# Attention scores on four 64 by 64 array tiles, two heads at a time, in an unrolled two-layer kernel

**Trace summary.** The page is one execution under the profiler, slowest core; times in us unless marked ns, Lnnn a source line. Parts: engine busy times, 40 slices in busy tenths (PEclk is TensorE's granted clock), DMA queues, the critical chain, the costliest instruction groups (busy, mean ns, idle before and its releaser), DMA issues.

```text
span 556.4 us, 16294 instructions
## 1 busy us (share of the span) xinstructions
PE 479.2 (86%) x6070; PEld 286.7 (52%) x6070; DVE 383.2 (69%) x1060; ACT 298.3 (54%) x525; POOL 232.2 (42%) x365
## 2 busy tenths in 40 slices
PE   7577476999888998898879897989899998999886
PEld 4365253455445554554345555555555554555464
DVE  5674547687688877977398859886788576666222
ACT  3312502756674658465464766567756684555621
POOL 2224645625552666175434654365445413202010
PEclk9799877789999999998899999999999999999899
DMA  4200460370027013600244014501260053010000
GB/s 134 77 19 1 122 100 4 104 117 26 27 89 114 28 28 105 116 27 4 73 102 80 21 46 116 88 26 27 98 106 3 26 135 70 4 27 3 3 26 19
DMA packets 40780, 32.54 MB, mean 58 GB/s; under 512 B 7157, under 2 KB 39414, under 8 KB 40702
## 3 DMA queue, kind: packets, MB, share of 16 engines
q1 hardware_dynamic: 36782, 29.18, 22.9%
q10 hardware_dynamic: 3920, 2.31, 2.0%
HBM read 19.43 MB, written 11.56 MB: 56 GB/s over the span
## 4 chain that ended last, share of the span: by engine, by line
PE 54%; DVE 13%; issue 12%; POOL 6%; ACT 6%; DMA 4%; SPq 3%; ACTq 1%; POOLq 0%; DVEq 0%
PE pv_bank L857 12%; PE row_bank L828 10%; PE col_bank L843 8%; PE end L779 5%; DVE row_max L1131 4%; PE front L779 3%; SPq L350 3%; PE front L773 2%; PE front L940 2%; PE front L944 2%; PE row_bank L816 2%; PE end L869 2%; PE col_bank L816 2%; DMA q_stack<-max_rows 1%; ACT k_stack L649 1%
## 5 line engine op out<-in xcount | busy, mean ns | idle before, releaser
L1131 DVE TENSOR_REDUCE row_max<-row_bank 128x1 f32<-128x384 f32 (+3 forms) x448 | 183.6, 454 | 87.7 <-PE row_bank L816 86.9
L690 ACT ACTIVATE probs<-col_bank 128x512 f32<-128x512 f32 x288 | 169.2, 595 | 114.1 <-PE col_bank L816 110.3
L828 PE MATMUL row_bank<-k_stack,q_stack 96*64 96x512 bf16 (+7 forms) x1024 | 118.4, 302 | 19.3 <-DVE row_max L1131 18.3
L843 PE MATMUL col_bank<-q_stack,k_stack 102*64 102x512 bf16 (+7 forms) x1024 | 113.8, 292 | 5.4 <-DMA q_stack<-max_rows 3.7
L857 PE MATMUL pv_bank<-probs,v_aug 128*32 128x256 f32 (+3 forms) x1536 | 91.9, 336 | 0.0
L828 PEld LDWEIGHTS row_bank<-k_stack,q_stack 96*64 96x64 bf16 x1024 | 40.5, 110 | 99.0 <-DVE row_max L1131 47.9
L816 PE MATMUL row_bank<-mask_row,identb 128*64 128x128 bf16 (+1 forms) x576 | 63.9, 218 | 1.3 <-issue 1.3
L816 PE MATMUL col_bank<-mask_col,identb 128*64 128x128 bf16 (+1 forms) x576 | 63.1, 216 | 0.0
L843 PEld LDWEIGHTS col_bank<-q_stack,k_stack 102*64 102x64 bf16 x1024 | 44.8, 111 | 25.3 <-issue 7.8
L857 PEld LDWEIGHTS pv_bank<-probs,v_aug 128*32 128x32 f32 x1536 | 32.7, 109 | 27.4 <-issue 19.9
L479 POOL TENSOR_TENSOR rstd<-var_eps,neg_half 128x4 f32<-128x4 f32 x32 | 35.2, 1101 | 19.8 <-DVE var_eps L992 15.7
(11 more groups left out here) (162 smaller groups left out, 750.3 us busy)
## 6 DMA issues: line engine op xcount, KB each, us to landing
k_stack<-k_parts SPq DMA_DIRECT2D x14, 384.0 KB, 6.9
q_parts<-qk_part SPq DMA_DIRECT2D x8, 384.0 KB, 2.9
q_stack<-q_parts SPq DMA_DIRECT2D x16, 192.0 KB
k_parts<-qk_part SPq DMA_DIRECT2D x7, 384.0 KB, 2.7
mod<-mod_rows SPq DMA_DIRECT2D x8, 320.0 KB, 3.4
x_in<-in_L_attn_x SPq DMA_DIRECT2D x8, 256.0 KB, 2.9
q_stack<-q_parts SPq DMA_DIRECT2D x16, 128.0 KB
q_stack<-max_rows SPq DMA_DIRECT2D x128, 3.0 KB
```

The source lines that it names most:

```text
L690: nc.scalar.activation(probs[:, g % 2, k], col_bank[(g + k) % 2][:, :], ACT.Exp)\
L828: pe.matmul(dst[HP * half:HP * (half + 1), c0:c0 + size], q_stack[0:KA, q, t, HP * i:HP * (i + 1)], k_stack[0:KA, q, 2 * t + half, 0:size] ...
L843: pe.matmul(dst[HP * half:HP * (half + 1), c0:c0 + size], k_stack[0:KB, q, 2 * t + half, HP * i:HP * (i + 1)], q_stack[0:KB, q, t, HP * i: ...
L1131: op = nc.vector.tensor_reduce(dst[:, pair, i:i + 1], src[:, c0:c0 + HP * (i + 1)], AX_X, ALU.max)
```

**Timings so far.**

| | before |
|---|---|
| median of 3 runs | 562.9 us (561.71 to 567.2) |
| profiled execution | 558.25 us, span 556.4 us |
| TensorE busy | 479.2 us (86%), 6070 matmuls |
| VectorE busy | 383.2 us (69%) |
| ScalarE busy | 298.3 us (54%) |
| GpSimd busy | 232.2 us (42%) |
| mean granted TensorE clock | 0.955 |

**Reference program.**

```python
q = split_heads(x @ Wq.T)          # 16 heads of 8 channels
k = split_heads(x @ Wk.T)
v = split_heads(x @ Wv.T)
sim = jnp.einsum('bhid,bhjd->bhij', q, k) / math.sqrt(hd)
sim = jnp.where(causal_mask, neg, sim)
sim_max = jnp.max(sim, axis=-1, keepdims=True)
exp_sim = jnp.exp(sim - sim_max)
denom = jnp.sum(exp_sim, axis=-1, keepdims=True) + jnp.exp(denom_bias)
attn = exp_sim / denom
out = jnp.einsum('bhij,bhjd->bhid', attn, v)
```

**Patch.**

- The stacked keys of each head lie on 64 partitions of their own (48 rows of parts, 3 of -1), and so do the queries: no zeros, half the array of keys, and no zero fill of it at the start (two ScalarE instructions).
- A score matmul contracts over 48 (51) rows in a 64 by 64 tile. Row scores of the two heads use the tiles (rows 0-63, columns 0-63) and (64-127, 64-127), column scores the tiles (0-63, 64-127) and (64-127, 0-63); so the heads' column scores, their probabilities and the values change halves. The masks are matmuls over 64 rows in the same tiles.
- Where a slot has both a row and a column unit, both are issued ahead of both masks.
- The loop is unrolled.

```diff
-KA = 2 * HALF
-KB = KA + 2 * PARTS
+KB = HALF + PARTS
 NEG = -1.0e30
...
-        k_stack = sb("k_stack", [P, 2, H, L], BF16)
+        k_stack = sb("k_stack", [P, 2, H // 2, L], BF16)
...
             for half in range(2):
-                eng.dma_start(by_half(k_stack[HALF * half:HALF * (half + 1), q], half),
+                eng.dma_start(k_stack[HP * half:HP * half + HALF, q],
                               k_dram[q].rearrange("j d (t s) l -> s (j d) t l", s=2)[half])
...
-            first, end = DEPTH - 2, NB - 1
-            end -= (end - first) % 2
-            for i in range(-1, first):
-                body(i, i % 2)
-            with eng.Fori(first, end - 1, 2) as i:
-                body(i, first % 2)
-                body(i + 1, (first + 1) % 2)
-            for i in range(end, NB + DEPTH - 2):
+            for i in range(-1, NB + DEPTH - 2):
                 body(i, i % 2)
...
-            sp.wait_ge(s["k_zero"], 3)
+            sp.wait_ge(s["neg_filled"], 1)
             for q in range(2):
                 for half in range(2):
-                    load(by_half(k_stack[KA + PARTS * half:KA + PARTS * (half + 1), q], half),
+                    load(k_stack[HP * half + HALF:HP * half + KB, q],
                          neg_one[:, :].unsqueeze(1).broadcast_to([PARTS, H // 2, L]), "ones_loaded")
-            sp.wait_ge(s["pool_const"], 6)
+            sp.wait_ge(s["pool_const"], 8)
...
-                        row = HALF * half
+                        row = HP * half
...
-                        load(q_stack[KA + PARTS * half:KA + PARTS * (half + 1), q, 2 * g + pair, :],
+                        load(q_stack[HP * half + HALF:HP * half + KB, q, 2 * g + pair, :],
...
-            nc.gpsimd.affine_select(mask_row[:, :, :], mask_row[:, :, :], [[0, 2], [-1, HP]], ALU.is_ge, NEG,
-                                    base=0, channel_multiplier=1).then_inc(s["pool_const"], 1)
-            nc.gpsimd.affine_select(mask_col[:, :, :], mask_col[:, :, :], [[0, 2], [1, HP]], ALU.is_ge, NEG,
-                                    base=0, channel_multiplier=-1).then_inc(s["pool_const"], 1)
+            for half in range(2):
+                pool.wait_ge(s["pool_const"], 2 * (half + 1))
+                rows = slice(HP * half, HP * (half + 1))
+                nc.gpsimd.affine_select(mask_row[rows, :, :], mask_row[rows, :, :], [[0, 2], [-1, HP]], ALU.is_ge,
+                                        NEG, base=0, channel_multiplier=1).then_inc(s["pool_const"], 1)
+                nc.gpsimd.affine_select(mask_col[rows, :, :], mask_col[rows, :, :], [[0, 2], [1, HP]], ALU.is_ge,
+                                        NEG, base=0, channel_multiplier=-1).then_inc(s["pool_const"], 1)
+            pool.wait_ge(s["pool_const"], 6)
             nc.gpsimd.memset(neg_half[:, :], -0.5).then_inc(s["pool_const"], 1)
             nc.gpsimd.memset(max_wide[:, :], 0.0).then_inc(s["pool_const"], 1)
-            nc.gpsimd.memset(neg_one[:, :], -1.0).then_inc(s["k_zero"], 1)
-            pool.wait_ge(s["pool_const"], 6)
+            nc.gpsimd.memset(neg_one[:, :], -1.0).then_inc(s["neg_filled"], 1)
+            pool.wait_ge(s["pool_const"], 8)
...
-            act.wait_ge(s["pool_const"], 6)
-            for q in range(2):
-                nc.scalar.activation(k_stack[:, q].rearrange("p h l -> p (h l)").bitcast(F32),
-                                     neg_half[:, 0:1].broadcast_to([P, H * L // 2]), ACT.Copy, scale=0.0)\
-                    .then_inc(s["k_zero"], 1)
...
-                        rows = slice(HP * half, HP * (half + 1))
+                        rows = slice(HP * (1 - half), HP * (2 - half))
...
-            def mask(dst, places, m, done):
+            def mask(dst, places, m, swap, done):
                 first, step = places[0], places[-1] - places[0]
                 for half in range(2):
-                    out = blocks(dst[HP * half:HP * (half + 1), :])[:, first:first + step + 1:max(step, 1)]
-                    mm = pe.matmul(out, identb[:, 0:HP], m[:, 0:len(places), :], start=False, stop=True,
+                    rows, at = slice(HP * half, HP * (half + 1)), HP * (half ^ swap)
+                    out = blocks(dst[at:at + HP, :])[:, first:first + step + 1:max(step, 1)]
+                    mm = pe.matmul(out, identb[rows, rows], m[rows, 0:len(places), :], start=False, stop=True,
                                    skip_group_check=True)
                 mm.then_inc(s[done], 1)
 
-            def row_unit(b, q, g, k):
+            def row_scores(b, q, g, k):
 
                 G = NG * b + g
+                if g == 0 and k == 0:
+                    if isinstance(b, int) and b == 0:
+                        pe.wait_ge(s["ones_loaded"], 16 * 4)
+                    pe.wait_ge(s["q_stacks"], 16 * 2 * PARTS * (b + 1))
+                    pe.wait_ge(s["k_stacks"], 16 * 2 * (b + 1))
                 pe.wait_ge(s["row_read"], floor0(NU * G + k - 1))
                 dst = row_bank[(g + k) % 2]
                 for n, (pair, i, c0) in enumerate(ROW_UNITS[k]):
                     for half in range(2):
-                        t, size = 2 * g + pair, HP * (i + 1)
-                        pe.matmul(dst[HP * half:HP * (half + 1), c0:c0 + size],
-                                  q_stack[0:KA, q, t, HP * i:HP * (i + 1)], k_stack[0:KA, q, 2 * t + half, 0:size],
+                        t, size, row = 2 * g + pair, HP * (i + 1), HP * half
+                        pe.matmul(dst[row:row + HP, c0:c0 + size],
+                                  q_stack[row:row + HALF, q, t, HP * i:HP * (i + 1)],
+                                  k_stack[row:row + HALF, q, t, 0:size],
                                   start=(n == 0), stop=False, skip_group_check=True)
-                mask(dst, [c0 // HP + i for _, i, c0 in ROW_UNITS[k]], mask_row, "row_ready")
-
-            def col_unit(b, q, g, k):
+
+            def row_mask(g, k):
+                mask(row_bank[(g + k) % 2], [c0 // HP + i for _, i, c0 in ROW_UNITS[k]], mask_row, 0, "row_ready")
+
+            def col_scores(b, q, g, k):
 
                 G = NG * b + g
                 if k == 0:
@@ -839,11 +836,21 @@
                 dst = col_bank[(g + k) % 2]
                 for n, (pair, i, c0) in enumerate(COL_UNITS[k]):
                     for half in range(2):
-                        t, size = 2 * g + pair, L - HP * i
-                        pe.matmul(dst[HP * half:HP * (half + 1), c0:c0 + size],
-                                  k_stack[0:KB, q, 2 * t + half, HP * i:HP * (i + 1)], q_stack[0:KB, q, t, HP * i:L],
+                        t, size, row = 2 * g + pair, L - HP * i, HP * half
+                        pe.matmul(dst[HP - row:2 * HP - row, c0:c0 + size],
+                                  k_stack[row:row + KB, q, t, HP * i:HP * (i + 1)], q_stack[row:row + KB, q, t, HP * i:L],
                                   start=(n == 0), stop=False, skip_group_check=True)
-                mask(dst, [c0 // HP for _, i, c0 in COL_UNITS[k]], mask_col, "col_ready")
+
+            def col_mask(g, k):
+                mask(col_bank[(g + k) % 2], [c0 // HP for _, i, c0 in COL_UNITS[k]], mask_col, 1, "col_ready")
+
+            def beside(b, T, start, shift):
+
+                for later in (0, shift):
+                    g, k = group_at(T - PERIOD * later, start)
+                    if k is not None and k < NU and (not isinstance(b, int) or 0 <= b + later < NB):
+                        return g, k
+                return None, None
 
             def weigh(b, q, h, burst):
 
@@ -877,15 +884,16 @@
                     busy(BUSY_LAST[T], row_bank[0])
                 g, k = group_at(T, T_ROW)
                 if k is not None and k < NU:
-                    if T == T_ROW and isinstance(b, int) and b == 0:
-                        pe.wait_ge(s["ones_loaded"], 16 * 4)
-                    if T == T_ROW:
-                        pe.wait_ge(s["q_stacks"], 16 * 2 * PARTS * (b + 1))
-                        pe.wait_ge(s["k_stacks"], 16 * 2 * (b + 1))
-                    row_unit(b, q, g, k)
+                    row_scores(b, q, g, k)
+                    if beside(b, T, T_COL, -1)[0] is None:
+                        row_mask(g, k)
                 g, k = group_at(T, T_COL)
                 if k is not None and k < NU:
-                    col_unit(b, q, g, k)
+                    col_scores(b, q, g, k)
+                    row_g, row_k = beside(b, T, T_ROW, 1)
+                    if row_g is not None:
+                        row_mask(row_g, row_k)
+                    col_mask(g, k)
...
-                            mm = pe.matmul(end[HP * half:HP * (half + 1), HP * i:HP * (i + 1)],
+                            mm = pe.matmul(end[HP * (1 - half):HP * (2 - half), HP * i:HP * (i + 1)],
...
```

(10 more changed lines are left out.)

**Predicted.** TensorE was taken to set the pace, with VectorE's unchanged load limiting the gain. From 562.9 us, 31 for the tiles and 5 for the start came off, unrolling counted 0: about 527 us, range 503 to 552.

**Outcome.** The edit saved 2.4% of the run time.

| | before | after |
|---|---|---|
| median | 562.31 us (6 runs, 559.64 to 567.2) | 548.42 us (6 runs, 544.57 to 553.03) |
| ratio, 95% interval | | 0.9758 (0.972 to 0.9795) |
| profiled execution, span | 558.25 us, 556.4 us | 553.03 us, 551.2 us |
| TensorE busy | 479.2 us (86%) | 457.8 us (83%) |
| VectorE busy | 383.2 us (69%) | 385.4 us (70%) |

The kernel became 2.4% faster, 13.9 us by the medians, where 36 us were forecast. The profiled execution of after is the slowest of its six, so its lines serve for shape and its time does not, and every ratio goes by the runs within 1.5% of their kernel's fastest.

A forecast was written before the change was run, and what follows sets the result against it.

The forecast's parts named there:

- The tiles overlap: In each slot on TensorE, row and column scores in four 64 by 64 tiles stream together: 0.57 to about 0.32 us.
- 31 us credited to the tiles: Over 288 slots, at most 72 us of TensorE time saved; about 45%, or 31 us, credited as on the path.
- VectorE behind TensorE: In steady stretches VectorE's load is unchanged, so a 60 us stretch can't shrink below about 48 us.
- Unrolling at 0 us: In the middle steps, unrolling removes register work and costs instruction traffic: 0 us net.
- 5 us for the zero fills at the start: At the start, two key stack zero fills, 7.13 us on the chain, go; other loads then pace, so 5 us credited.
- The way to slower: Tiles don't overlap and the row mask waits behind column scores, 0.25 us later in 288 slots: about 582 us; chance 0.06.

**Why the direction was right and the size wrong.**

**What moved the time.** Of the 13.9 us that the whole change saved, the unrolling alone accounts for about 11: the kernel with the old tiles and the loop written out took 549.7 us against 560.9, where the whole change took 548.4 against 562.3. The new tiles added only 1 to 2 us on top (548.4 against 549.7 us, ratios 0.9758 and 0.9793 with overlapping intervals), and the main reason that the runs show is the clock. TensorE's mean granted clock fell from 0.955 to between 0.88 and 0.89. With 256 filler matmuls that brought it back to 0.953 the changed kernel took 537.2 us, 11 us less, though the fillers are added work. The same fillers did not help the unrolled kernel with the old tiles: it took 562.2 us instead of 549.7, at 0.975 (on another chip, where the kernel before took 563.9). So the lower clock cost the changed kernel 11 us or more. At a held clock the tiles are worth between 12.5 us (537.2 against 549.7, fillers on the new tiles alone) and 25 us (537.2 against 562.2, fillers on both). The four middle batches of the traces say the same: 229.3 us with the old tiles unrolled at a clock of 0.99, 228.9 with the new ones at 0.87, and 216.7 with the new ones and fillers at 0.99. The new tiles in the kernel that still has its loop were not run.

**The tiles overlap: right.** The prediction took a slot's scores and masks from 0.57 to 0.32 us, since four 64 by 64 tiles can work at once; a unit took 0.31 us. The Trainium skill, "TensorEngine Tiling (Array Packing)", Key Properties, says that tiles operate independently and that different tiles run weight loads and matmuls in parallel; this trace agrees, with row and column scores 0.02 us apart.

**31 us credited to the tiles: the step that failed.** The sum credited 31 us, as about 45% (which would be 32) of the 72 us that the overlap saves at most; on top of the unrolling the tiles gave 1 to 2. Two things were wrong in this term. The first is the clock: the duration rows of the kernel before were taken at clock 1.00, and the sum used them for a TensorE that would do the same work in less time and wait more. That cost 11 us or more. The second is the share itself: even at a held clock the tiles are worth 12.5 to 25 us and not 31, so the credit was 6 to 18 us too large. Where between these bounds each lies stays open, as the fillers' own cost in the changed kernel was not measured by itself.

The clock falls in the stretch with no weighted sums. In the 16 us from 220 us on it went from 1.00 before to 0.57, and the engine passed 153 matmuls instead of 192; the same happens one batch later, at 278 us. The unrolled kernel with the old tiles, in the same 16 us, kept most of it:

```profile
220.00:236.00 16.00, 14.66 (x189) 9.24 (x191) 14.10 (x45) 7.93 (x14) 2.58 (x7) 0.89 0.63 101
```

The Trainium skill, "TensorE: Matmul & The Clock Gate", Part 1, says that a block sets the clock by how busy the array has been and that "the default state is throttled, and activity releases the throttle". These traces agree: in the 7 us ahead of the fall the engine was busy for 5.44 us instead of 6.23, and fillers in those slots kept the clock at 1.00. The busy time alone doesn't tell how much of the clock is lost: the unrolled kernel with the old tiles was busy for 5.51 us in the same 7 us and yet kept a mean of 0.89 in the 16 us from 220 us on.

**VectorE behind TensorE: right in kind.** The prediction discounted the tiles' gain since VectorE's load stays. VectorE's share of the chain that ended last rose from 13% to 23%, and the time that TensorE's weight loads for the row scores waited for its reading of the row banks from 47.9 to 68.5 us over the run. With half of that reading left out the changed kernel took 529.4 us, 19 us less, at a clock of 0.914; with the fillers in place the halving was worth 8 us. So the clock is not the only limit: the halved reading gave more than the fillers did, at a lower clock. How much of this belongs to the new tiles is open, since the old ones were not run with half the reading.

```profile
PEld row_bank L828 <- DVE row_max L1131: 47.9, 85, 1.8
```

```profile
PEld row_bank L822 <- DVE row_max L1139: 68.5, 98, 1.8
```

These are the waits of TensorE's weight loads before and after: us in total, times, longest us.

**Unrolling at 0 us: wrong, it gave 11.** The prediction set the register work against instruction traffic. The traffic did not grow: the two instruction queues moved 0.84 and 0.22 MB before, 0.79 and 0.18 MB after. And the trace of before had a sign that went unread: near 263.9 to 266.8 us, where the loop jumps back, TensorE, VectorE and ScalarE have next to nothing to do, with 2.88 us of "issue" ahead of a matmul whose inputs were there. The share of "issue" in the chain is no such sign: it is 12% before, 7% in the unrolled kernel with the old tiles, and 12% again in the changed kernel, which is unrolled too.

**5 us for the zero fills at the start: wrong, they gave 0.** The first row scores start at 79.6 us before and at 80.3 after, the first query projection is copied at 55.93 and 56.34 us. The 7.13 us of fills stood on the chain, but a memset of VectorE (1.76 us twice), the loads, and a wait without a recorded cause of 6.10 us before and 6.67 us after lead to the same moment.

**The way to slower did not occur.** The prediction's strongest way to a slower kernel was that the tiles would not overlap while the row mask, and with it VectorE, came later. They overlapped, and with the row mask ahead of the column scores the kernel took 547.0 us, the same.

**The sum.** Term by term the prediction had 31 us for the tiles, 5 for the fills and 0 for the unrolling, 36 in all; the runs show 1 to 2, 0 and 11, which is 12 to 13 of the 13.9 measured. The shortfall of 22 us is thus, within a microsecond or two, the tiles' 29 and the fills' 5, less the 11 of the loop, which the sum had at nothing. Of the tiles' 29 us at least 11 are the clock's; it would be 24 if the fillers cost the changed kernel as much as they cost the other, and the rest is a credit that was too large. That the kernel became clearly faster at all, and that its time lies inside the stated 503 to 552 us, was luck in this sense: it rests on the unrolling, for which the sum had nothing.

**What to carry to other kernels.**

A change that makes TensorE's part shorter in a kernel where it also waits for others can lose its clock: read the granted clock by stretches of a batch ahead of it, and price the stretch with the fewest matmuls at half clock. If it falls, cheap fillers in just those slots are worth a try; here they gave 11 us where the clock had been lost, and cost some 12.5 us where it hadn't. A control with the same fillers in the other kernel tells whether the clock is the cause, but the difference of the two is an upper bound of what the tiles are worth, since the fillers weigh on both. Measure unrolling by itself: a gap in which the three busiest engines idle at once on "issue", where the loop jumps back, is the loop, and a bundled change hides what it brings.

**What the runs showed of the hardware that was not expected.**

- Matmuls of different tiles pass each other: with two row masks between them in the program, the column scores started at 211.40 us, 0.02 us behind the row scores, and the masks at 211.62. The Trainium skill, "TensorE: Matmul & The Clock Gate", Part 2, says that only weight loads are pulled ahead and that the matmuls themselves stay in program order; these records differ for matmuls of separate tiles. The records don't say in which order they were handed to the array.
- The two diagonal tiles, in different rows of the array, wrote the two partition halves of one PSUM bank at the same time: the row scores of both heads are in the records as one pair from 255.76 us on, 0.38 us each.
- At a loop's jump back, once in this kernel, TensorE did nothing for 2.88 us, and of the 2.80 us from 263.9 us on VectorE worked for 0.06, ScalarE for 0.20 and GpSimd for 1.18.
